# L1 distances as straight programs, routing's logits read a turn later, its slot list built by three engines, and token rows gathered when a buffer has been transposed

### What does this kernel compute?

```python
x = conv_attention(x)                       # B=2, 64x64 positions, D=256
t = x.reshape(2, 4096, 256)
def _l1(q, k, v):                           # one of four heads, E=64 channels each
    d = jnp.sum(jnp.abs(q[:, :, None, :] - k[:, None, :, :]), axis=-1)
    return jnp.einsum('bnm,bme->bne', jax.nn.softmax(-d, axis=-1), v)
t = t + concatenate([sdp, cosine, _l1, l2 heads of layernorm(t)])
def _moe(tokens, router_w, w1, b1, w2, b2): # 8 experts, the best 2 per token
    probs = jax.nn.softmax(tokens @ router_w.T, axis=-1)
    rw, re = jax.lax.top_k(probs, 2)
    rw = rw / jnp.maximum(rw.sum(-1, keepdims=True), 1e-12)
    combine = zeros((N, 8)).at[arange(N)[:, None], re].set(rw)
    out = tokens
    for e in range(8):
        h = jax.nn.gelu(tokens @ w1[e] + b1[e], approximate=False)
        out = out + combine[:, e:e + 1] * (h @ w2[e] + b2[e])
    return out
t = t + _moe(layernorm(t))
```

### Which lines change?

In `distances` the hardware loops of SyncE, GpSimd, ScalarE and VectorE become straight programs over 16 half passes; TensorE keeps one loop of 128 rounds of four tiles. SyncE now requests ScalarE's rows too (parts of three rows in place of four), GpSimd's come in two parts, a first slice of the keys comes first, and presets, empty copies and GpSimd's gate are gone. In `route` the logits are copied two pairs later in place of one; the list's left operands are made by VectorE eight at a time, the right ones by VectorE, GpSimd and ScalarE in turn. In `experts` a gather of token rows waits for the transposition that frees its buffer, no longer for the tile's end.

```diff
@@ distances, SyncE
-            for u in range(RING):
-                sp.sem_inc(stored[u], 16)
-                sp.sem_inc(back_in[u], 16)
...
+            load_keys(0, 0, early=True)
+            for part in range(2):
+                load_front(part, 0)
+            for part in range(len(PARTS)):
+                load_scalar(part, 0)
+            for part in range(2):
+                load_back(part, 0)
+            load_keys(0, 0, first=EARLY)
+            load_keys(0, 1)
+            for h in range(PASSES):
+                for t in range(TILES):
+                    if h + 1 < PASSES:
...
+                        if t == last:
+                            for part, (first, end) in enumerate(PARTS):
+                                sp.wait_ge(abs_done, N_SCALAR * (TILES * h + last) + end)
+                                load_scalar(part, h + 1)
+                    leave(TILES * h + t)
@@ distances, TensorE
-                pe.wait_ge(d_copied, EMPTY + g - 1)
+                pe.wait_ge(d_copied, g + 1)
...
-            with pe.Fori(0, 2 * HELD) as h:
-                with pe.Fori(0, LOOP - 1) as j:
-                    for u in range(RING):
-                        tile(h, j, u)
+            with pe.Fori(0, ALL // RING) as j:
                 for u in range(RING):
-                    tile(h, LOOP - 1, u)
+                    tile(j, u)
@@ distances, ScalarE
-                    if after and t == TILES - 1:
-                        act.wait_ge(abs_done, N_SCALAR * g + end)
-                        load_part(part, *after)
...
-                with act.Fori(0, HELD // B - 1) as n:
-                    half_pass(first + n, 0, batch, (first + n, 1))
-                    half_pass(first + n, 1, batch, (first + n + 1, 0))
...
+            for h in range(PASSES):
                 for t in range(TILES):
+                    tile(h, t)
@@ route, GpSimd (its third of the right operands; before, all the left ones)
-            for n in range(ENTRIES):
...
-                pool.tensor_scalar(at_low[:, n % 4, :], marks_sb[:, IOTA_AT:IOTA_AT + P], low[:, c, t:t + 1], None,
-                                   ALU.is_equal).then_inc(low_ready, 1)
+            for n in range(1, ENTRIES, 3):
...
+                pool.tensor_scalar(at_high[:, n % 6, :], marks_sb[:, BLOCK_AT:BLOCK_AT + SLOT_BLOCKS],
+                                   high[:, c, t:t + 1], marks_sb[:, TOKEN_AT + t:TOKEN_AT + t + 1],
+                                   ALU.is_equal, ALU.mult).then_inc(high_ready[1], 1)
@@ route, VectorE
-                if k:
-                    take_logits(k - 1)
+                if k >= 2:
+                    take_logits(k - 2)
                 make_base(k)
+            take_logits(NP - 2)
             take_logits(NP - 1)
...
+                dve.tensor_tensor(at_low[:, m % 2, :, :],
+                                  marks_sb[:, IOTA_AT:IOTA_AT + P].unsqueeze(1).broadcast_to([P, 8, P]),
+                                  low[:, c, t:t + 8].unsqueeze(2).broadcast_to([P, 8, P]),
+                                  ALU.is_equal).then_inc(low_ready, 1)
@@ experts, GpSimd
-                    pool.wait_ge(y_done, j - 3)
+                    pool.wait_ge(turned, j - 3)
                 for b in range(TB):
                     n = TB * j + b
                     pool.indirect_dma_start(u_sb[:, s, b, :], None, u, at(slot_token[:, n:n + 1])).then_inc(u_in[s], 16)
+                if j >= 4:
+
+                    pool.wait_ge(y_done, j - 3)
                 pool.indirect_dma_start(w_sb[:, s, :], None, wrows, at(tile_row[:, j:j + 1])).then_inc(w_in[s], 16)
```

More of the change, by code:

```diff
@@ L1592, in distances @@
     PERIOD = N_FRONT + N_BACK
-    CHAIN = TILES * PERIOD
-    CHAIN0 = PERIOD
+    STEPS = PERIOD - 1
+    CHAIN = TILES * STEPS
+    PASSES = 2 * HELD
+    ALL = PASSES * TILES
+    EARLY = 4
     assert N_FRONT == N_BACK and RING * N_SCALAR % TURN == 0
-    PARTS = [(0, 4), (4, 8), (8, 12), (12, N_SCALAR)]
+    PARTS = [(n, n + 3) for n in range(0, N_SCALAR, 3)]
     SOME = N_FRONT // 2
+    P_PARTS = [(0, 3), (3, N_POOL)]
     with ExitStack() as ctx:
@@ L1624, in distances @@
         less_in = a.sem("less_in")
+        early_in = a.sem("early_in")
         preset = a.sem("preset")
@@ L1628, in distances @@
         chain = a.sem("chain")
+        acc_done = a.sem("acc_done")
         abs_done = a.sem("abs_done")
@@ L1635, in distances, with rows_of @@
         back_in = [a.sem(f"back_in{u}") for u in range(RING)]
-        EMPTY = LEAD + 1
-        TURNED0 = EMPTY * N_SCALAR
         block = a.block()
         ks_tiles = ks.rearrange("(t p) m -> p t m", p=P)
-        def rows_of(first, count, i):
-            return rows2[first:first + count, bass.ds(i * QW, QW)].partition_broadcast(P)
+        def rows_of(first, count, h):
+            i = h // 2
+            return rows2[first:first + count, i * QW:(i + 1) * QW].partition_broadcast(P)
         @block.sync
@@ L1687, in half_tiles @@
-            def half_tiles(i, half, after):
-                h = 2 * i + half
-                with sp.Fori(0, LOOP - 1) as j:
-                    for u in range(RING):
[L1691 to L1696, removed]
-                for u in range(RING):
[L1698 to L1728, removed]
@@ L1729, in _, with load_keys @@
-            for u in range(RING):
-                sp.wait_ge(stored[u], 16 * (2 * HELD * LOOP + 1))
+            def load_keys(batch, half, first=0, early=False):
+                tiles = slice(first, EARLY if early else TILES)
+                for sb, at, count, ready in ((dks_sb[:, half, :, :], FRONT_AT[half], PERIOD, dks_in[half]),
+                                             (aks_sb[:, half, :, :], E + SCALAR_AT[half], N_SCALAR, aks_in[half]),
+                                             (less_sb, 2 * E, 2, less_in)):
+                    if half == 0 or ready is not less_in:
+                        sp.dma_start(sb[:, tiles, :], ks_tiles[:, batch * TILES + tiles.start:batch * TILES + tiles.stop,
+                                                               at:at + count]
+                                     ).then_inc(early_in if early else ready, 16)
@@ new lines, in load_front, with load_back, load_scalar @@
+            def load_front(part, h):
+                n = SOME * part
+                sp.dma_start(fq_sb[:, n:n + SOME, :], rows_of(FRONT_AT[h % 2] + n, SOME, h)).then_inc(fq_in[part], 16)
+            def load_back(part, h):
+                n = SOME * part
+                sp.dma_start(bq_sb[:, n:n + SOME, :], rows_of(BACK_AT[h % 2] + n, SOME, h)).then_inc(bq_in[part], 16)
+            def load_scalar(part, h):
+                first, end = PARTS[part]
+                sp.dma_start(aq_sb[:, first:end, :], rows_of(SCALAR_AT[h % 2] + first, end - first, h)
+                             ).then_inc(aq_in[part], 16)
@@ new lines, in place, with leave @@
+            def place(g):
+                i, t = g // (2 * TILES), g % TILES
+                return out_tiles[:, i * QT:(i + 1) * QT, t * P:(t + 1) * P]
+            def leave(g):
+                u = g % RING
+                sp.wait_ge(d_copied, 2 + g + 1)
+                sp.dma_start(place(g), d_sb[:, u, :, :]).then_inc(stored[u], 16)
+                if g + 3 < ALL and (g + 3) // TILES % 2:
+                    b = (g + 3) % RING
+                    if g:
+                        sp.wait_ge(stored[b], 16 * ((g - 1) // RING + 1))
+                    sp.dma_start(d_sb[:, b, :, :], place(g + 3)).then_inc(back_in[b], 16)
@@ new lines, in _ @@
+            load_keys(0, 0, early=True)
[10 more added lines that the diff above has]
+                    if h + 1 < PASSES:
+                        last = TILES - 1
+                        if t == last - 3:
+                            sp.wait_ge(chain, CHAIN * h + N_FRONT + STEPS * (last - 1) + 2 * SOME - 1)
+                            load_front(0, h + 1)
+                            sp.wait_ge(chain, CHAIN * h + N_FRONT + STEPS * last)
+                            load_front(1, h + 1)
+                        if t == last - 2:
+                            sp.wait_ge(chain, CHAIN * h + N_FRONT + STEPS * last + SOME)
+                            load_back(0, h + 1)
+                            sp.wait_ge(acc_done, TILES * (h + 1))
+                            load_back(1, h + 1)
+                        if t == last:
[3 more added lines that the diff above has]
+                    leave(TILES * h + t)
+                batch = 2 * h // PASSES
+                if h % 2 == 0 and batch < (2 * h + 4) // PASSES < B:
+                    load_keys(batch + 1, 0)
+                if h % 2 and batch < (2 * h + 2) // PASSES < B:
+                    load_keys(batch + 1, 1)
@@ L1739, in load_keys, with load_rows, tile @@
                                                          POOL_AT[0]:POOL_AT[0] + 2 * N_POOL]).then_inc(pks_in, 16)
-            def load_rows(i, half):
```

(195 more changed lines are left out.)

77 lines of the change are left out of this document (38 added, 39 removed).

### What does the profiler show before the change?

How to read it: one execution, slowest core, us unless ns; L and a number is a source line. 1 busy time by engine, 2 the same in 40 slices (tenths; PEclk the granted TensorE clock), 3 DMA queues, 4 the chain that set the end, 5 groups by cost and what they waited for, 6 DMA issues and landing times. The chain is left out here.

```text
span 14314.1 us, 277919 instructions
## 1 busy us (share of the span) xinstructions
PE 13033.7 (91%) x97380; PEld 11643.6 (81%) x97380; DVE 11889.2 (83%) x14221; ACT 11304.6 (79%) x12963; POOL 8527.8 (60%) x6165
## 2 busy tenths in 40 slices
PE   8999759999999999999999999999999887889774
PEld 6878439999999999999999999999888666778643
DVE  3444569999999999999999999999888888978642
ACT  3323339999999999999999999999877777889611
POOL 0000249999999999999999999999600000000055
PEclk9999879999999999999999999999999999999877
DMA  3010351331331332232223313313200105400245
GB/s 101 16 34 15 108 142 35 105 103 33 110 98 58 90 94 86 68 89 90 67 84 95 89 57 99 108 34 103 71 23 10 42 12 222 172 25 25 64 146 169
DMA packets 1126355, 1142.63 MB, mean 80 GB/s; under 512 B 120976, under 2 KB 994128, under 8 KB 1117232
## 3 DMA queue, kind: packets, MB, share of 16 engines
q1 hardware_dynamic: 1023200, 775.89, 17.8%
q0 software_dynamic: 70736, 233.28, 5.5%
q10 hardware_dynamic: 31744, 125.83, 2.7%
HBM read 726.23 MB, written 408.62 MB: 79 GB/s over the span
## 5 line engine op out<-in xcount | busy, mean ns | idle before, releaser
L1852 ACT ACTIVATE distances_diff<-distances_aq,distances_aks 128x1024 f32<-128x1024 f32 x7680 | 8029.9, 1262 | 253.5 <-PE distances_d_ps L1809 141.1
L1809 PE MATMUL distances_d_ps<-ident,distances_diff 128*128 128x128 f32 x61440 | 7237.9, 276 | 237.4 <-DVE distances_d L1923 94.3
L1809 PEld LDWEIGHTS distances_d_ps<-ident,distances_diff 128*128 128x128 f32 x61440 | 6718.8, 142 | 689.8 <-ACT distances_diff L1852 436.7
L1756 POOL TENSOR_TENSOR distances_p_acc<-distances_p_acc,distances_p_max 128x1024 f32<-128x1024 f32 x2048 | 4890.3, 2388 | 49.1 <-POOL distances_p_acc L1756 0.9
L1888 DVE SCALAR_TENSOR_TENSOR distances_m_ps<-distances_fq,distances_dks,distances_m_ps 128x1024 f32<-128x1024 f32 x2560 | 3283.2, 1282 | 9.3 <-DMA distances_fq<-rows 6.8
L1888 DVE SCALAR_TENSOR_TENSOR distances_m_ps<-distances_bq,distances_dks,distances_m_ps 128x1024 f32<-128x1024 f32 x2560 | 3281.6, 1282 | 10.1 <-DMA distances_bq<-rows 7.7
L1751 POOL TENSOR_SCALAR distances_p_max<-distances_pq,distances_pks 128x1024 f32<-128x1024 f32 x2048 | 2281.2, 1120 | 0.0
L739 POOL DMA_DIRECT2D attended<-l_o x64 | 45.6, 712 | 1564.7 <-DVE l_o L937 1520.3
L419 PE MATMUL attend_o_ps<-attend_v,attend_t 128*128 128x256 f32 x4096 | 957.6, 380 | 0.0
L915 DVE TENSOR_TENSOR l_t<-l_t_ps,l_t 128x512 fp32r<-128x512 f32 x1024 | 690.2, 687 | 210.4 <-ACT l_t L968 202.9
L419 PEld LDWEIGHTS attend_o_ps<-attend_v,attend_t 128*128 128x128 f32 x4096 | 749.4, 191 | 86.7
(11 more groups left out here) (262 smaller groups left out, 16044.4 us busy)
## 6 DMA issues: line engine op xcount, KB each, us to landing
dist<-distances_d SPq DMA_DIRECT2D x512, 512.0 KB, 3.7
distances_d<-dist SPq DMA_DIRECT2D x256, 512.0 KB, 5.0
l_s<-dist SPq DMA_DIRECT2D x32, 4096.0 KB, 12.2
distances_aq<-rows ACTq DMA_DIRECT2D x48, 2048.0 KB, 13.4
distances_fq<-rows SPq DMA_DIRECT2D x32, 1536.0 KB, 12.9
distances_bq<-rows SPq DMA_DIRECT2D x32, 1536.0 KB, 15.0
distances_pq<-rows POOLq DMA_DIRECT2D x16, 2560.0 KB, 19.6
parts<-project_sT POOLq DMA_DIRECT2D x64, 576.0 KB, 4.4
```

Source lines behind the costliest of these rows:

```text
L1756: pool.tensor_tensor(p_acc[:, u, :], p_acc[:, u, :], p_max[:, n % 3, :], ALU.add).then_inc(sum_done, 1)
L1809: mm = pe.matmul(d_ps[:, par, t * P:(t + 1) * P], src[:, t * P:(t + 1) * P], ident[:, :], is_transpose=True, start=start and t * P % BANK ...
L1852: act.activation(diff[:, (N_SCALAR * t + n) % TURN, :], aq_sb[:, n, :], ACT.Abs, bias=aks_sb[:, half, t, n:n + 1], scale=0.5).then_inc(abs ...
```

### How fast was the old version?

| | us |
|---|---|
| median of 3 runs (lowest, highest) | 14308.01 (14305.13, 14309.84) |
| the profiled execution's time, its span | 14315.68, 14314.1 |
| stretch 2130 to 6000 (3870): PE, DVE, ACT, POOL busy | 3805.42, 3778.96, 3796.31, 3669.10 |
| stretch 13400 to 14314 (914): PE, DVE, ACT, POOL busy | 543.98, 353.74, 195.05, 430.69 |

### Did it help?

The edit saved 1.7% of the run time.

The changed kernel takes 14065.74 us (median of 4 runs, 14062.25 to 14067.46) beside 14308.22 us for the kernel before, by then the median of four: 242.5 us less, a ratio of 0.983 with a 95% interval from 0.9813 to 0.9848. The profiled execution took 14066.42 us with a span of 14064.8 us, 249.3 us under the span of before.

| stretch | before, us | after, us | less by |
|---|---|---|---|
| to the last copy of the distances | 10306.7 | 10197.9 | 108.8 |
| heads, not changed, to routing's first addition | 3188.6 | 3179.5 | 9.1 |
| routing's loop, to the last logits | 182.7 | 103.5 | 79.2 |
| routing's choice and list | 109.9 | 89.9 | 20.0 |
| experts' tiles, to the last tile's result | 355.9 | 323.9 | 32.0 |

A forecast was written before the change was run, and what follows sets the result against it. The prediction took the distance stage's three elementwise engines as almost without a gap, ScalarE's idle bounding unrolling's return there; turns 70, start 15, routing 55, list 20 and experts 20 sum to 180 us: 14130 us, 8 chances in 10 between 14020 and 14250.

The forecast's parts named there:

- The turns: Distance stage, changes between half passes: of some 9 us lost per half pass 4.5 come back, 70 us.
- 155 us of ScalarE's: Distance stage: ScalarE's idle 1.9% over 8,220 us, about 155 us, bounds what unrolling can return there.
- requests through SyncE: Distance stage: SyncE requests ScalarE's rows behind its wait for VectorE's copy; ScalarE waits 3 to 5 us each turn.
- The strongest way to a slower kernel: Requests behind VectorE's copy stall ScalarE some 16 us at 16 turns, costing 110 us: 14370 us; chance of slower 0.08.
- The start: Distance stage's start: keys come first and TensorE waits for no empty copy; 15 us.
- Routing's loop: Routing: VectorE waits 80 us for logits, which a turn later are there; 55 us come back.
- other handshakes: Routing's loop: of VectorE's 80 us wait only 55 us are counted, as other handshakes close up.
- The list: Routing's list: matmuls alone take 69 us of TensorE, so splitting the comparisons gives only some 20 us of waits.
- The experts: Experts: TensorE's waits for token rows, 49 us with the first fill, shrink by about 20 us.
- limit of 8.0 us a tile: Experts: TensorE is the limit, at 8.0 us a tile.

### Why was the prediction right, and which of its terms were off?

The prediction, 14130 us in a range of 14020 to 14250, had the direction, and the time, 14065.74, lies in the range; it took 178 us of gain for what became 242.

- The main cause of the 242 us is waits taken away in three stages. With the old distance stage put back alone the kernel took 14174.6 us, so routing and the experts gave 133 us with some 5 us of the heads, above all 79 us in routing's loop, where VectorE had waited for logits, and the distances 109. Of these 109 the trace puts 62 on ScalarE's waits at the turns from one half pass (32 key tiles) to the next, some 25 on its pace between the turns, and 14 to 15 on the stage's start; some 7 are not placed.
- The turns were forecast at 70 us: of some 9 us of ScalarE's idle lost at each, 4.5 were to come back. This term was nearly right: ScalarE's waits over the 15 turns fell from 161 to 99 us, 62 us, or 4.1 of 10.7 at each. That loops hold engines at their jumps was right too: the old stage merely unrolled took 14125.7 us, 49 us less than the same stage with loops, and in its trace, the fastest of four runs, ScalarE waits 98 us at the turns, no more than after the whole change.
- The term that the prediction lacked is ScalarE's pace. GpSimd's old program had one tiny gate instruction in each tile; with it ScalarE takes 1.0438 us an evaluation, without it 1.0403. Put back alone into the changed kernel, it cost 19 us (14085.1 us). The prediction looked at idle time only, 155 us of ScalarE's as the bound of what unrolling returns, and idle time does not show a pace. With it the half passes, 505.4 us each after 511.5, gave 92 us over the stage where 70 were forecast.
- The 70 also had some luck in it, for the prediction did not price GpSimd's requests of rows. With the gate and GpSimd's one late request put back, the changed kernel took 14144.2 us, 78.5 us more, and ScalarE waited 150 us at the turns, hardly less than the 161 of before. GpSimd then has no spare time (32 tiles at 15.41 us and 16 us of wait nearly fill a half pass of 510 us), and its 2.5 MB of rows are asked for between those of VectorE, whose back rows land in 17.0 us in place of 10.2; TensorE waited only some 4 us for GpSimd's sums. The late request alone cost 16 us, with VectorE's back rows landing in 14.6 us. Both together cost 43 us more than their sum by the medians, and 21 by the fastest run with both; in the traces some 36 are waits of ScalarE at the turns. That GpSimd's late transfers make these waits is inferred from when rows were asked for and when they landed, and it is not the whole: in the old stage merely unrolled VectorE's back rows land in 15.8 us, and ScalarE's waits at the turns are 98 us all the same.
- That requests through SyncE cost ScalarE 3 to 5 us a turn in waits for rows was about right: it waited 5.8 us a turn, and 11.6 us in all for nothing that the profile shows. With its requests moved back to itself, 3.1 us a turn stayed, but it lost 2.2 us a turn on making them, and the kernel gained 14.5 us in all. The strongest way to a slower kernel, a stall of 16 us a turn, stayed far off.
- The start, forecast at 15 us, gave 14 to 15, and 17.0 by the first operation behind the first turn.
- Routing's loop, forecast at 55 us, gave 79. The mechanism was right: VectorE's wait for the logits fell from 80.4 to 4.3 us. The allowance for "other handshakes" was the error; none took the wait's place. The DMA engines are now the nearest to full, busy 0.99 of the loop after 0.63.
- The list, forecast at 20 us, gave 20.0, but by luck in part: that the matmuls "alone take 69 us" was the busy time of a queue that was fed slowly. The same 256 show 45.3 us now at a granted clock that was no higher (0.94 after 0.97). The gain came out of this time, which the prediction took as fixed: from the first matmul to the last 52.7 us in place of 74.3.
- The experts, forecast at 20 us, gave 32.0: TensorE's waits for token rows fell from 25 to 3, from 49.4 to 20.0 us, where the prediction let 20 us come back. Its limit of 8.0 us a tile was no limit: from one tile's result to the next pass 7.76 us now at the median, and 8.04 did before, with single ones of up to 15.1.
- The heads between, not changed, took 9 us less, which the prediction had not. With the old distance stage put back they took 4.6 us more than after the change; what causes it was not tried.

### What carries over to other kernels?

Split the round into the pace of the engine that sets its length and that engine's waits, and do so before and after: a forecast from idle time alone misses the pace, here 25 of 92 us. Ask also of an engine for which nobody waits how much spare time a round leaves it: in the changed kernel, GpSimd without spare time asked for its rows late, the others' rows took longer to land, and 78.5 us were lost. Outer loops were paid for here at most of their jumps by whoever waited for that engine; unrolling them was enough, and TensorE's inner loop of four tiles could stay. The busy time of a queue that is fed slowly can overstate what its work needs (68.8 us for what now takes 45.3). Moving a request to another engine moves its price too: weigh the wait that it adds against the time that the request takes on the engine.

### What did the runs show of the hardware?

A tiny instruction of GpSimd's (128x1, 0.19 us, once a tile) goes with a slower pace of ScalarE's large evaluations, 1.0437 us in place of 1.0403, with GpSimd waiting for TensorE in both runs; the kernel without it, but with GpSimd's one late request, shows 1.0402. Why is open. Jumps of the inner loop of TensorE, four tiles long, show no hold; the 11 holds at jumps of its outer loop are 8 us on average (91.3 us). In the changed kernel VectorE's back rows, 1536 KB a request, landed in 10.2 us at the median with GpSimd's 2.5 MB asked for in two parts from 24 us ahead on; with these asked for in one part, 10 to 17 us ahead, in 14.6 us, and with the gate as well, 4 to 13 us ahead, in 17.0 us. A request for rows by ScalarE itself goes with a gap of 0.45 us between its evaluations.
